# Layer 1's ReLU, bias and addition as one maximum on VectorE, in a two-layer convolution kernel on eight cores

## The chip, the cores and the metric

The kernel runs on the eight cores of one Trainium2 chip. Each core holds two of the 16 images and does the same work; nothing is exchanged. The metric is the device time of the slowest core in microseconds, and lower is better. The engines are called PE (TensorE, matrix products), DVE (VectorE), ACT (ScalarE), POOL (GpSimd) and SP (SyncE, which issues transfers) in the rows.

## What is computed

`x` has 16 images of 128 channels and 128 x 128 pixels in float32. Two layers each add something to it, and each begins with a normalisation over groups of four channels (`_gn`).

```python
# layer 0
x = x + _L0_conv_ref(_gn(x), ...)   # 1x1 to 256 channels, a 3x3 kernel per image and channel,
                                    # y * tanh(softplus(y)), 1x1 back to 128 channels
# layer 1
x = x + _L1_conv_ref(_gn(x), ...)

def _L1_conv_ref(x, freq_mask, amp_w, amp_b, phase_w, phase_b):
    xf = fftshift(fft(x, axis=1), axes=1) * freq_mask
    amp = einsum('bchw,oc->bohw', xf.real, amp_w) + amp_b
    ph = einsum('bchw,oc->bohw', xf.imag, phase_w) + phase_b
    xi = ifft(ifftshift(complex(amp, ph), axes=1), axis=1)
    return relu(real(xi))
```

The transform of layer 1 runs over the channels, so that up to its ReLU this layer is one 128 x 128 matrix and a bias on the normalised x: x + relu(L x + b). L is `lt` times the group's 1/sigma, called `lpt`; b is `lb`.

## The kernel before

**Strips.** An image is 16 strips of 8 rows (1024 elements in each of the 128 partitions), so a core has N = 32 strips, and each engine runs a list of 32 slots written by hand. Slot n of an engine holds what it does around strip n. The halves of a strip (t = 0, 1; 512 elements) are worked on singly where PSUM is involved. Semaphores tie the engines together, and each engine takes its own list strictly in order.

**Layer 0.** TensorE makes the hidden channels (`product_b`, `product_side`) and, for part of the pixels, the 3x3 convolution itself (`conv`); VectorE does the rest of the 3x3 taps for a strip: 8 taps of 1024 elements (`tap`, L1014) and 8 side taps of 512 (`side_tap`, L1027), alternating. ScalarE evacuates PSUM (`evacuate`, `evacuate_side`), makes the first tap of each row of taps (`first_tap`, `first_tap_side`), and applies Mish (`mish_conv`, `mish_taps`, `mish_side`). TensorE then makes `product_out(n, t)` into `psO`, and two slots later VectorE adds it to x in place (`residual(n - 2, t)`, L1047), with the sum for the normalisation in its accumulator; ScalarE adds the squares (`squares_1`). VectorE also splits each strip of x into two float16 parts (`cast`, L1040), early in its slot.

**Layer 1.** It begins for the first image in slot 19 (LAG1 = 19; m = n - 19 is its strip), when this image's sums are known. VectorE folds 1/sigma into `lpt` (`fold_1`, L1000). TensorE makes `layer1(m, t)` (L807) into the single bank `psL`: (m, 0) in the middle of its slot, (m, 1) near its end, with `product_side(n + 2, 1)` as the next thing in its queue. ScalarE reads the bank with ReLU and bias into a buffer (`relu(m, t)`, L488: `zt` for t = 0, `w1f`, printed as `packed`, for t = 1). GpSimd adds the buffer to x (`add`, L1215) in its next slot. TensorE's next product into `psL` waits for `relu_done`. SyncE stores a strip once both halves are `added`.

**Behind the loop.** Six halves of image 0 are left (the list LEFT); TensorE's `left(q)` (L907) spreads them over free banks, ScalarE's `left_relu` (L637) and GpSimd's `add` finish them. `left(4)` uses `psL` again, and stands in TensorE's queue ahead of the four output products of strips 30 and 31. Then come the last sums, the fold for image 1, and 16 final strips of image 1: products into three pairs of banks in turn (L935), ReLU on ScalarE (L667), addition on VectorE (L1155), store.

**Where the queues touch at the start of a slot.** VectorE's slot n begins with `side_tap(n, 1)`, which needs ScalarE's `first_tap_side(n)` (L441). Ahead of that one in ScalarE's list stand `evacuate_side(n + 1, 1)` (L424), which needs TensorE's `product_side(n + 1, 1)`, and `mish_conv(n - 1)` (L451).

Of the kernel before, what the change touches and what calls it, by code (L numbers as in the profile page):

```python
# [33 lines left out]
def conv_preact_kernel(nc, x, dft, weights, vecs, valid_m, w2_t, out):  # L34
    ctx = ExitStack()
    with ctx:  # L36
# [113 lines left out]
        relu_done = sem("relu_done")  # L150
# [41 lines left out]
        final_relu = sem("final_relu")  # L192
# [46 lines left out]
        def relu_z(t):  # L239
            return (zt[:], w1f)[t]  # L240


# [15 lines left out]
        def left_z(q):  # L258
            return (tsum[:, 0:TP], tsum[:, TP:SP], tprod[:, 0:TP], tprod[:, TP:SP],
                    y1[:, N % 2, 0:TP], y1[:, N % 2, TP:SP])[q]  # L260

# [6 lines left out]

        def final_z(s):
            return wm[:, s // 2 % 2, s % 2, :]  # L270
# [54 lines left out]
        def _(eng):  # L325
# [155 lines left out]
            def relu(m, t):  # L481
                i = m // STRIPS
                if m % STRIPS + t == 0:
                    eng.wait_ge(layer1_bias_ready, i + 1)
                eng.wait_ge(layer1_mm, 2 * m + t + 1)
                if m >= 1:
                    eng.wait_ge(added, 2 * m + t - 1)
                act(relu_z(t), psL[:], ACT.Relu, bias=lb[:, i % 2:i % 2 + 1]).then_inc(relu_done, 1)  # L488


# [68 lines left out]
            def slot(n):  # L559
# [31 lines left out]
                if m >= 1:  # L591
                    relu(m, 0)
                if n + 2 < N:
                    evacuate(n + 2, 0)
                if m == 0:
                    relu(m, 0)
# [18 lines left out]
                if m >= 0:  # L615
                    relu(m, 1)
# [9 lines left out]
            last, lb_last = N - 1, lb[:, (B - 1) % 2:(B - 1) % 2 + 1]  # L626
# [6 lines left out]

            def left_relu(q):
                m, t = LEFT[q]
                eng.wait_ge(layer1_mm, 2 * m + t + 1)
                act(left_z(q), left_bank(q), ACT.Relu, bias=lb[:, 0:1]).then_inc(relu_done, 1)  # L637
# [11 lines left out]
            left_relu(0)  # L649
            left_relu(1)  # L650
            squares_1(N - 2)
            for q in range(2, len(LEFT) - 1):
                left_relu(q)
# [5 lines left out]
            left_relu(len(LEFT) - 1)  # L659
            layer1_bias(B - 1, small_setup)  # L660
            eng.wait_ge(layer1_bias_ready, B)
            for s in range(STRIPS):
                if s >= 4:
                    eng.wait_ge(final_added, s - 3)
                for c0, c1 in final_parts(s):
                    eng.wait_ge(layer1_mm, 2 * (N - STRIPS) + 2 * s + c1 // TP)
                    act(final_z(s)[:, c0:c1], final_pair(s)[:, c0:c1], ACT.Relu, bias=lb_last).then_inc(final_relu, 1)  # L667
# [652 lines left out]
```

## Time and profile before

| | before |
|---|---|
| time, median of 3 runs | 689.57 us (689.54 to 691.36) |
| the profiled execution | 691.78 us, span of its slowest core (core 1) 690.0 us |
| spans of the eight cores | 685.4 to 690.0 us |
| granted clock of TensorE, mean of a core | 0.843 to 0.880 of full speed |
| VectorE busy | 631.4 us, 92% of the span |
| TensorE busy | 544.3 us, 79% |
| ScalarE busy | 329.8 us, 48% |
| GpSimd busy | 96.3 us, 14% |

All rows below are of core 1. A row in order of time gives start, duration (both us), engine, line and operation, the tensors written and read, their shapes, the count, and in brackets how long the engine had been idle and what ended that. In the first row of a strip of TensorE's work several matrix instructions may be merged. A float32 product of 512 columns shows as two matmul records. A group row gives count, then busy us and mean ns, then idle us.

### The profile page before, as it was taken

What the parts mean: (1) busy time and instruction counts of PE and PEld (TensorE: products, weight loads), DVE (VectorE), ACT (ScalarE), POOL (GpSimd) and SP (SyncE); (2) the same over time, 40 slices, a digit from 0 to 9 for tenths busy, and PEclk for the clock granted to TensorE, in tenths of its full rate; (3) what the DMA queues carried; (4) which work ended last, traced back from release to release, by engine and by line L of the source; (5) the groups of instructions that cost most, each with busy time, mean ns of one, the idle gap of its engine ahead of it and who ended that gap; (6) DMA issues with size and microseconds to landing.
All of it is one profiled execution on the core that took longest, in us unless ns stands there. A gap on an engine that the chain in (4) does not pass through costs nothing. (4 is left out here: it accounts for less than half of the span.)

```text
span 690.0 us, 6145 instructions; the slowest of 8 cores (685.4 to 690.0 us)
## 1 busy us (share of the span) xinstructions
PE 544.3 (79%) x2008; PEld 238.1 (35%) x2008; DVE 631.4 (92%) x766; ACT 329.8 (48%) x569; POOL 96.3 (14%) x93
## 2 busy tenths in 40 slices
PE   1058896887787778699679598898989898986796
PEld 1034343333333334244233243333333343432242
DVE  3756999999999999999999999999999999998364
ACT  1268746556555454354435444444334444422554
POOL 0412000000000002511100022221122221121400
PEclk9999898789789989888888888877878787886787
DMA  8942432222261211111111122222333330000266
GB/s 260 334 147 78 97 78 61 52 46 56 60 176 34 57 17 16 16 16 16 16 15 16 17 60 63 69 57 56 77 76 76 77 76 32 30 30 30 92 243 243
DMA packets 16815, 52.99 MB, mean 77 GB/s; under 512 B 2064, under 2 KB 2064, under 8 KB 16784
## 3 DMA queue, kind: packets, MB, share of 16 engines
q1 hardware_dynamic: 12240, 44.31, 20.2%
q0 software_dynamic: 4032, 7.34, 7.8%
q10 hardware_dynamic: 512, 0.96, 0.4%
q8 instruction: 16, 0.26, 0.2%
q14 instruction: 15, 0.12, 0.1%
HBM read 43.16 MB, written 16.78 MB: 87 GB/s over the span
## 5 line engine op out<-in xcount | busy, mean ns | idle before, releaser
L1014 DVE SCALAR_TENSOR_TENSOR y<-xh,vectors,y 128x1024 f32<-128x1024 f32 x224 | 300.3, 1341 | 0.0
L1027 DVE SCALAR_TENSOR_TENSOR ys<-side,vectors,ys 128x512 f32<-128x512 f32 x256 | 198.0, 774 | 0.2 <-ACT ys L441 0.2
L796 PE MATMUL psO<-wm,packed 128*128 128x512 f32 x256 | 135.5, 659 | 1.5 <-DVE X L1047 1.5
L744 PE MATMUL psA<-hi,w2p 128*128 128x512 f16 (+5 forms) x324 | 115.4, 411 | 0.0
L744 PE MATMUL psA<-hi,wa 128*128 128x512 f16 (+5 forms) x324 | 110.8, 396 | 2.8 <-POOL wa L1190 2.8
L479 ACT ACTIVATE wm<-X 128x1024 f32<-128x1024 f32 x31 | 32.8, 1057 | 109.5 <-DVE X L1047 109.5
L455 ACT ACTIVATE wm<-y 128x1024 f32<-128x1024 f32 x31 | 32.8, 1057 | 96.2 <-DVE y L1014 96.2
L796 PEld LDWEIGHTS psO<-wm,packed 128*128 128x128 f32 x256 | 53.5, 211 | 54.8 <-issue 49.6
L744 PE MATMUL psA<-lo,w2p 128*128 128x512 f16 (+4 forms) x162 | 63.4, 410 | 0.0
L744 PE MATMUL psA<-lo,wa 128*128 128x512 f16 (+4 forms) x162 | 61.0, 396 | 0.0
L432 ACT ACTIVATE tsum<-xh,vectors 128x1024 f32<-128x1024 f32 x32 | 36.7, 1148 | 42.1 <-DVE y L1014 42.1
L774 PE MATMUL psB<-hi,wb 128*128 128x512 f16 x44 | 21.7, 493 | 42.9 <-DVE lo L1040 42.9
L1203 POOL DMA_DIRECT2D hi<-in_x_dram x28 | 15.6, 557 | 263.6 <-PE psA L744 263.6
L1047 DVE SCALAR_TENSOR_TENSOR X<-psO,vectors,X 128x512 f32<-128x512 f32 x64 | 47.2, 737 | 5.0 <-PE psO L796 5.0
L744 PEld LDWEIGHTS psA<-hi,w2p 128*128 128x128 f16 x324 | 33.9, 109 | 46.7 <-issue 36.7
L744 PEld LDWEIGHTS psA<-hi,wa 128*128 128x128 f16 x324 | 33.0, 107 | 45.8 <-issue 25.8
L1014 DVE SCALAR_TENSOR_TENSOR y<-xh,vectors,tsum 128x1024 f32<-128x1024 f32 x32 | 40.7, 1271 | 0.0
L1215 POOL TENSOR_TENSOR X<-X,packed 128x512 f32<-128x512 f32 x13 | 23.5, 1807 | 98.7 <-ACT packed L488 98.7
L411 ACT ACTIVATE xh<-psB,vectors 128x512 f32<-128x512 f32 x44 | 29.9, 682 | 11.8 <-PE psB L776 11.8
L1155 DVE TENSOR_TENSOR X<-X,wm 128x1024 f32<-128x1024 f32 (+1 forms) x17 | 19.6, 1161 | 17.0 <-ACT wm L667 17.0
L1040 DVE TENSOR_TENSOR lo<-X,hi 128x1024 f16<-128x1024 f32 x28 | 33.9, 1210 | 0.0
L807 PE MATMUL psL<-X,lpt 128*128 128x512 f32 x52 | 31.7, 697 | 2.2 <-ACT packed L488 1.4
(215 smaller groups left out, 684.8 us busy)
## 6 DMA issues: line engine op xcount, KB each, us to landing
X<-in_x_dram SPq DMA_DIRECT2D x48, 512.0 KB, 4.8
out_dram<-X SPq DMA_DIRECT2D x31, 512.0 KB, 2.7
hi<-in_x_dram POOLq DMA_DIRECT2D x28, 256.0 KB, 5.0
X<-in_w_t_dram SPq DMA_DIRECT2D x2, 640.0 KB, 20.1
X<-in_w_t_dram SPq DMA_DIRECT2D x2, 512.0 KB, 20.7
packed<-in_weights_dram ACTq DMA_DIRECT2D x1, 640.0 KB, 12.2
out_dram<-X SPq DMA_DIRECT2D x2, 256.0 KB, 3.3
wm<-in_dft_dram ACTq DMA_DIRECT2D x1, 256.0 KB, 4.7
```

The source lines that it names most:

```text
L411: act(xh[:, r0:r0 + 4, 1:1 + W], ps, ACT.Identity, bias=b1).then_inc(hidden_ready, 1)
L432: act(rows_of(tsum[:]), xh[:, 8 * j:8 * j + 8, 0:W], ACT.Copy, scale=kk[i % 2][:, TAPS:TAPS + 1]).then_inc(tap_first, 1)
L455: act(wm[:, n % 2, 1, :], tap_y(n), ACT.Mish).then_inc(mish_done, 1)
L479: act(wm[:, n % 2, 0, :], strip(n), ACT.Square, accum_out=sq1[:, s:s + 1]).then_inc(x1_squared, 1)
L744: last = mm(o[:, r:r + q, 0:cols], w, src[:, at:at + q, SIDE + dx - 1:SIDE + dx - 1 + cols], start=(tap == ORDER[0] and w is wh and src is ...
L796: last = mm(psO[:, t, :], woutt[:, h, :], wm[:, n % 2, h, t * TP:(t + 1) * TP], start=(h == 0), stop=(h == 1))
L807: mm(psL[:], lpt[:], half(m, t), start=True, stop=True).then_inc(layer1_mm, 1)
L1014: V.scalar_tensor_tensor(out=rows_of(tap_y(n)), in0=xh[:, 8 * j + dy:8 * j + dy + 8, dx:dx + W], scalar=kk[i % 2][:, TAPS + k:TAPS + k + 1 ...
L1027: V.scalar_tensor_tensor(out=side_y(n), in0=side[:, 8 * j + dy:8 * j + dy + 8, dx:dx + SIDE], scalar=kk[i % 2][:, k:k + 1], in1=side_y(n), ...
L1040: V.tensor_tensor(lo[:, 8 * j:8 * j + 8, :], rows_of(strip(n)), hi[:, 8 * j:8 * j + 8, :], ALU.subtract).then_inc(lo_ready, 1)
L1047: V.scalar_tensor_tensor(out=half(n, t), in0=psO[:, t, :], scalar=boutp[:, 0:1], in1=half(n, t), op0=ALU.add, op1=ALU.add, accum_out=sum1[ ...
L1215: P.tensor_tensor(half(m, t), half(m, t), z, ALU.add).then_inc(added, 1)
```

## The change

ReLU(z + b) + x is max(z + b + x, x). The identity is added to `lpt` when 1/sigma is folded in, so that the product gives z + x directly. What is left is max(z + x + b, x): one SCALAR_TENSOR_TENSOR on VectorE that reads the bank in PSUM and x, and writes x (`finish`). ScalarE's ReLUs and GpSimd's additions of layer 1 are gone, in the loop, in the LEFT list and in the final strips. Semaphores `relu_done` and `final_relu` are gone; TensorE waits for `added` and `final_added` in their place.

```diff
 # VectorE, fold_1
-                V.tensor_scalar(lpt[:], lt[:], st["1"]["r"], None, ALU.mult).then_inc(layer1_folded, 1)
+                V.scalar_tensor_tensor(out=lpt[:], in0=lt[:], scalar=st["1"]["r"], in1=ident,
+                                       op0=ALU.mult, op1=ALU.add).then_inc(layer1_folded, 1)
...
 # VectorE, new
+            def finish(m, t, bank):
+
+                i = m // STRIPS
+                if m % STRIPS + t == 0:
+                    eng.wait_ge(layer1_bias_ready, i + 1)
+                eng.wait_ge(layer1_mm, 2 * m + t + 1)
+                V.scalar_tensor_tensor(out=half(m, t), in0=bank, scalar=lb[:, i % 2:i % 2 + 1], in1=half(m, t),
+                                       op0=ALU.add, op1=ALU.max).then_inc(added, 1)
...
 # VectorE, in slot(n), after tap(n, 1)
+                if m >= 1:
+                    finish(m - 1, 1, psL[:])
...
 # after residual(n - 2, 1)
+                if m >= 1:
+                    finish(m, 0, psL[:])
...
 # at the slot's end
+                if m == 0:
+                    finish(m, 0, psL[:])
...
 # TensorE, layer1
                 if m + t >= 1:
-                    eng.wait_ge(relu_done, 2 * m + t)
+                    eng.wait_ge(added, 2 * m + t)
...
 # TensorE, behind the loop
-            eng.wait_ge(relu_done, LEFT[0][0] * 2)
+            eng.wait_ge(added, LEFT[0][0] * 2)
             left(4)
...
 # VectorE, final strips
-                    eng.wait_ge(final_relu, s + 1 + c0 // TP)
-                    V.tensor_tensor(strip(m)[:, c0:c1], strip(m)[:, c0:c1], final_z(s)[:, c0:c1],
-                                    ALU.add).then_inc(final_added, 1)
+                    eng.wait_ge(layer1_mm, 2 * m + c1 // TP)
+                    if s == 0:
+                        eng.wait_ge(layer1_bias_ready, B)
+                    V.scalar_tensor_tensor(out=strip(m)[:, c0:c1], in0=final_pair(s)[:, c0:c1],
+                                           scalar=lb[:, (B - 1) % 2:(B - 1) % 2 + 1], in1=strip(m)[:, c0:c1],
+                                           op0=ALU.add, op1=ALU.max).then_inc(final_added, 1)
...
 # ScalarE: relu, left_relu and the final ReLUs removed; GpSimd: add removed
```

The order of instructions on VectorE where slot 19 ends and slot 20 begins (`y` rows are taps, `ys` rows side taps, the `lo` row is the cast), before:

```order
L1014 SCALAR_TENSOR_TENSOR y<-xh,vectors,y 128x1024
L1027 SCALAR_TENSOR_TENSOR ys<-side,vectors,ys 128x512
L1014 SCALAR_TENSOR_TENSOR y<-xh,vectors,y 128x1024
L1027 SCALAR_TENSOR_TENSOR ys<-side,vectors,ys 128x512
L1040 TENSOR_TENSOR lo<-X,hi 128x1024
L1014 SCALAR_TENSOR_TENSOR y<-xh,vectors,tsum 128x1024
L1027 SCALAR_TENSOR_TENSOR ys<-side,vectors,ys 128x512
```

And with the change, the same place:

```order
L982 SCALAR_TENSOR_TENSOR ys<-side,vectors,ys 128x512
L969 SCALAR_TENSOR_TENSOR y<-xh,vectors,y 128x1024
L1011 SCALAR_TENSOR_TENSOR X<-psL,vectors,X 128x512
L982 SCALAR_TENSOR_TENSOR ys<-side,vectors,ys 128x512
L995 TENSOR_TENSOR lo<-X,hi 128x1024
L969 SCALAR_TENSOR_TENSOR y<-xh,vectors,tsum 128x1024
L1011 SCALAR_TENSOR_TENSOR X<-psL,vectors,X 128x512
```

Two finishes (L1011) have come in: finish(0, 0) as the last instruction of slot 19, finish(0, 1) after the first tap of slot 20.

TensorE's list has the same instructions in the same order as before. What it waits for near the end of its slot 19 reads thus with the change (the `psL` row is `layer1(0, 1)`, the three rows below it are `product_side(21, 1)`, then slot 20 begins); before, the `psL` row had relu_done in place of added:

```order
L698 MATMUL psA<-hi,w2p 128x63
L761 MATMUL psL<-X,lpt 128x512 [waits added]
L741 MATMUL psB<-hi,wb 128x260 [waits hidden_ready]
L742 MATMUL psB<-lo,wb 128x260
L743 MATMUL psB<-hi,wb 128x260
L698 MATMUL psA<-hi,w2p 128x512 [waits lo_ready,mish_done]
```

What moved is the wait alone: these products now stand behind an instruction of VectorE instead of one of ScalarE.

VectorE behind the loop, with the change (L1011 are finishes, L1002 residuals; before, only the four residuals stood here, in one row). The first row is the last tap:

```order
L969 SCALAR_TENSOR_TENSOR y<-xh,vectors,y 128x1024
L1011 SCALAR_TENSOR_TENSOR X<-psL,vectors,X 128x512
L1011 SCALAR_TENSOR_TENSOR X<-psB,vectors,X 128x512 x2
L1002 SCALAR_TENSOR_TENSOR X,vectors<-psO,vectors,X 128x512
L1011 SCALAR_TENSOR_TENSOR X<-psS,vectors,X 128x512
L1002 SCALAR_TENSOR_TENSOR X,vectors<-psO,vectors,X 128x512
L1011 SCALAR_TENSOR_TENSOR X<-psA,vectors,X 128x512
L1011 SCALAR_TENSOR_TENSOR X<-psL,vectors,X 128x512
L1002 SCALAR_TENSOR_TENSOR X,vectors<-psO,vectors,X 128x512 x2
```

The `psL` row right after the last tap is finish(12, 1); TensorE's `left(4)` now waits for it.

## Rows read from the trace of the kernel before

**Rows 1.** Head of the page: busy us, share of the span, instructions.

```profile
span 690.0 us, 6145 instructions; the slowest of 8 cores (685.4 to 690.0 us)
PE 544.3 (79%) x2008; PEld 238.1 (35%) x2008; DVE 631.4 (92%) x766; ACT 329.8 (48%) x569; POOL 96.3 (14%) x93
```

**Rows 2.** Taps and side taps by line: duration ns as min/median/max.

```profile
L1014 DVE SCALAR_TENSOR_TENSOR y<-xh,vectors,y x224: 1264/1271/2300, 63.0 to 634.3; 128x1024 f32<-128x1024 f32 x112
...
L1027 DVE SCALAR_TENSOR_TENSOR ys<-side,vectors,ys x256: 728/737/1568, 60.6 to 633.6; 128x512 f32<-128x512 f32 x128
```

**Rows 3.** Groups of VectorE, 402 to 636 us: busy us, mean ns | idle.

```profile
L1014 DVE SCALAR_TENSOR_TENSOR y<-xh,vectors,y 128x1024 f32<-128x1024 f32 x87 | 125.9, 1448 | 0.0
L1027 DVE SCALAR_TENSOR_TENSOR ys<-side,vectors,ys 128x512 f32<-128x512 f32 x99 | 79.5, 803 | 0.0
```

**Rows 4.** VectorE in order of time: start us, duration us, line.

```profile
395.30 0.28 DVE L1000 TENSOR_SCALAR lpt<-lt,vectors 128x128 f32<-128x128 f32 x1
...
462.71 2.30 DVE L1014 SCALAR_TENSOR_TENSOR y<-xh,vectors,y 128x1024 f32<-128x1024 f32 x1
...
486.64 1.21 DVE L1040 TENSOR_TENSOR lo<-X,hi 128x1024 f16<-128x1024 f32 x1
...
505.56 1.21 DVE L1040 TENSOR_TENSOR lo<-X,hi 128x1024 f16<-128x1024 f32 x1
...
509.75 0.73 DVE L1047 SCALAR_TENSOR_TENSOR X<-psO,vectors,X 128x512 f32<-128x512 f32 x1
...
510.42 1.29 DVE L1027 SCALAR_TENSOR_TENSOR ys<-side,vectors,ys 128x512 f32<-128x512 f32 x1
```

**Rows 5.** GpSimd in order of time: its additions beside those taps, and the last.

```profile
462.10 1.82 POOL L1215 TENSOR_TENSOR X<-X,packed 128x512 f32<-128x512 f32 x1 [7.97 <-ACT packed L488]
...
509.89 1.26 POOL L1215 TENSOR_TENSOR X<-X,zt 128x512 f32<-128x512 f32 x1 [7.35 <-ACT zt L488]
...
648.03 1.26 POOL L1215 TENSOR_TENSOR X<-X,y 128x512 f32<-128x512 f32 x1 [3.10 <-ACT y L637]
```

**Rows 6.** All engines in order of time where layer 1 begins.

```profile
403.57 1.10 PE L807 MATMUL psL<-X,lpt 128*128 128x512 f32 x2
...
405.31 0.49 ACT L424 ACTIVATE side<-psB,vectors 128x260 f32<-128x260 f32 x1
...
406.14 0.75 ACT L441 ACTIVATE ys<-side,vectors 128x512 f32<-128x512 f32 x1
...
410.03 0.74 DVE L1027 SCALAR_TENSOR_TENSOR ys<-side,vectors,ys 128x512 f32<-128x512 f32 x1
```

**Rows 7.** TensorE in order of time, after waits and in the run of work.

```profile
449.80 0.61 PE L774 MATMUL psB<-hi,wb 128*128 128x512 f16 x1 [3.20 <-DVE lo L1040]
...
455.54 0.50 PE L744 MATMUL psA<-hi,w2p 128*128 128x512 f16 x1
...
525.74 0.44 PE L774 MATMUL psB<-hi,wb 128*128 128x512 f16 x1 [1.18 <-DVE lo L1040]
...
532.33 0.43 PE L744 MATMUL psA<-hi,w2p 128*128 128x512 f16 x1
...
630.76 2.07 PE L907 MATMUL psL<-X,lpt 128*128 128x512 f32 x2 [5.68 <-ACT packed L488]
```

**Rows 8.** VectorE's last tap, and ScalarE's last ReLU, in order of time.

```profile
634.27 1.27 DVE L1014 SCALAR_TENSOR_TENSOR y<-xh,vectors,y 128x1024 f32<-128x1024 f32 x1
...
684.66 0.69 ACT L667 ACTIVATE wm<-psO,vectors 128x512 f32<-128x512 f32 x1 [0.30 <-PE psO L935]
```

**Rows 9.** The chain that ended last: start us, us, what.

```profile
632.84 9.95 PE psO L796 x16
...
648.04 1.34 DVE lpt L1000
...
653.69 1.81 PE psA L935 x4
...
657.32 2.10 PE psO L935 x4
```

More of the change, by code:

```diff
@@ L149, in conv_preact_kernel @@
         layer1_mm = sem("layer1_mm")
-        relu_done = sem("relu_done")
         added = sem("added")
@@ L191, in conv_preact_kernel @@
         final_added = sem("final_added")
-        final_relu = sem("final_relu")
         CONSTS = 3
@@ L479, in squares_1 @@
                 act(wm[:, n % 2, 0, :], strip(n), ACT.Square, accum_out=sq1[:, s:s + 1]).then_inc(x1_squared, 1)
[L481 to L488, printed above, removed]
             eng.dma_start(wm[:, 1, 0, 0:4 * C], dft).then_inc(consts_in, 16)
@@ L623, in _ @@
                 slot(n)
-            last, lb_last = N - 1, lb[:, (B - 1) % 2:(B - 1) % 2 + 1]
+            last = N - 1
             def tile(t):
@@ L632, in tile @@
                 act(side_mish(last)[:, rows], side_y(last)[:, rows], ACT.Mish).then_inc(mish_done, 1)
[L634 to L637, printed above, removed]
             def last_squares(t):
@@ L648, in _ @@
                 tile(t)
-            left_relu(0)
-            left_relu(1)
             squares_1(N - 2)
-            for q in range(2, len(LEFT) - 1):
-                left_relu(q)
             for t in range(2):
@@ L658, in _ @@
             root("1", B - 1)
-            left_relu(len(LEFT) - 1)
             layer1_bias(B - 1, small_setup)
[L661 to L667, printed above, removed]
         @block.tensor
@@ L921, in _ @@
             group_moments("1", B - 1, small_setup)
-            eng.wait_ge(relu_done, LEFT[0][0] * 2 + 1)
+            eng.wait_ge(added, LEFT[0][0] * 2 + 1)
             left(5)
@@ L929, in _ @@
                 if s == 2:
-                    eng.wait_ge(relu_done, 2 * (N - STRIPS))
+                    eng.wait_ge(added, 2 * (N - STRIPS))
                 if s >= 3:
-                    eng.wait_ge(final_relu, s - 2)
+                    eng.wait_ge(final_added, s - 2)
                 pair = final_pair(s)
@@ L1078, in slot @@
             def slot(n):
-                b, s = n // STRIPS, n % STRIPS
+                b, s, m = n // STRIPS, n % STRIPS, n - LAG1
                 build = b < B - 1
@@ L1135, in slot, with finish_left @@
                 tap(n, 8)
+                if m == 0:
+                    finish(m, 0, psL[:])
             for n in range(N):
                 slot(n)
+            def finish_left(q):
+                m, t = LEFT[q]
+                finish(m, t, left_bank(q))
+            finish(N - LAG1 - 1, 1, psL[:])
+            finish_left(0)
+            finish_left(1)
             residual(N - 2, 0)
+            finish_left(2)
             residual(N - 2, 1)
+            finish_left(3)
+            finish_left(4)
             for t in range(2):
@@ L1150, in _ @@
             scaled_means("1", B - 1)
+            finish_left(5)
             for s in range(STRIPS):
@@ L1211, in cast @@
                                 ALU.subtract).then_inc(lo_ready, 1)
-            def add(m, t, z):
-                eng.wait_ge(relu_done, 2 * m + t + 1)
-                P.tensor_tensor(half(m, t), half(m, t), z, ALU.add).then_inc(added, 1)
             eng.wait_ge(consts_in, 16 * CONSTS)
@@ L1227, in slot @@
             def slot(n):
-                b, s, m = n // STRIPS, n % STRIPS, n - LAG1
+                b, s = n // STRIPS, n % STRIPS
                 build = b < B - 1
-                if m >= 1:
-                    for t in range(2):
-                        add(m - 1, t, relu_z(t))
                 if 1 <= n < N - 3:
@@ L1251, in _ @@
                 slot(n)
-            for t in range(2):
-                add(N - LAG1 - 1, t, relu_z(t))
-            for q, (m, t) in enumerate(LEFT):
-                add(m, t, left_z(q))
 def _layout(inputs):
```

13 lines of the change are left out of this document (removed).

## The prediction

> **What bounds the kernel now.** I read the head of the profile page first: VectorE is busy 92% of the span, TensorE 79% [rows 1]. The instruction groups of 402 to 636 us, with layer 1 under way, then show no idle time ahead of VectorE's taps [rows 3]: the missing 8% lies outside the strip loop. So in the loop every microsecond on VectorE counts, and a microsecond taken from ScalarE or TensorE counts only if VectorE waits for it. After the loop this turns round: the chain of waits runs over TensorE, with the strips' output products from 632.84 us and the final products to the end [rows 9].
>
> Next I read how long VectorE's own instructions take. A tap of 128x1024 has a median of 1271 ns but a maximum of 2300, a side tap 737 and 1568 [rows 2]. In the stretch with layer 1 the means are 1448 and 803 ns [rows 3]. The rows in time order show the cause: the tap that starts at 462.71 us takes 2.30 us, while GpSimd's addition started at 462.10; the side tap at 510.42 takes 1.29 us beside an addition that started at 509.89 [rows 4, 5]. The residual at 509.75, the same operation with one operand in PSUM, lies beside that addition and takes 0.73 us. GpSimd's two additions therefore cost VectorE 2.30 - 1.27 = 1.03 and 1.29 - 0.74 = 0.55, together 1.58 us in each slot. A slot is 505.56 - 486.64 = 18.92 us from cast to cast [rows 4], so 17.34 without them.
>
> **What the change takes from VectorE.** 26 additions fall into the loop. From the means over 402 to 636 us: 87 taps x (1448 - 1271) = 15.4 us, 99 side taps x (803 - 737) = 6.5 us, together 21.9 [rows 2, 3]; from 13 slots at 1.58 it is 20.5, and more in the first and last slot, where both additions met a 1024 tap (2 x 1.03 each): 21.5. I take 21.6. Six more additions stand behind the loop; one of them overlaps the fold of `lpt`.
>
> **What it adds to VectorE.** 25 finishes in the loop, each a SCALAR_TENSOR_TENSOR 128x512 from PSUM and X, the residual's form without its accumulator. The residual starts at 509.75 and the next instruction at 510.42: 0.67 us of the engine [rows 4]. 25 x 0.665 = 16.6 us. The fold with the identity has two tensor operands instead of one; between 512 and 1024 elements the form costs (1271 - 737)/512 = 1.04 ns per element [rows 2], so some 340 ns at 128 against 280 for the old fold at 395.30 [rows 4]: +0.1. Balance on VectorE in the loop: -21.6 + 16.6 + 0.1 = -4.9 us; a slot becomes 17.34 + 1.33 = 18.67 us instead of 18.92.
>
> The Trainium skill weighs in against such a change (Perfetto Trace Analysis, section Optimizing Scalar/DVE Operations): with a saturated VectorE, moving work off to ScalarE or even GpSimd may pay, though the two share a read port. By its first half alone this step would read +16.6; rows 2 to 5 say -4.9, which fits its second half.
>
> **The first new wait: entry to layer 1.** The second product of a strip, `layer1(m,1)`, now waits in TensorE's queue for `added` in place of `relu_done`, and behind it stands `product_side(n+2,1)`. In slot 19 the first finish is VectorE's last instruction. So: finish(0,0) ends only where slot 19 ends, 410.03 - 2.06 (no stalls) + 0.1 + 0.74 = 408.8 us, while TensorE ran this product at 403.57 before [rows 6]. The product then starts after a wait of 5 us. How fast? After 5.68 us of idle time two matmul records of this form took 2.07 us (630.76, the lower of the two clock levels, 1.2 GHz), against 1.10 at 403.57 [rows 6, 7]. Taking the slow case: 408.9 + 2.1, side product 0.7, so 411.6; then ScalarE's side evacuation, Mish and first side tap, 405.31 to 406.14 + 0.75 = 1.58 us [rows 6]: 413.3. The first side tap of VectorE's slot 20 needs exactly that result. VectorE is ready at 408.7: a stall of **+4.6 us**, once (3.3 if the product runs at the full level).
>
> **The following slots.** `layer1(m,0)` now waits for finish(m-1,1), which ends 3.75 us into VectorE's slot. Before, the wait of TensorE stood a few matmuls later, at the product that needs the cast, and the idle time (3.20 us at 449.80, 1.18 at 525.74) is the same stock of slack, only moved [rows 7]. From the finish to VectorE's next slot: product 1.05, output product 2.1, then the work that ran from 525.74 to 532.33, 6.6, and ScalarE's 1.6 [rows 6, 7]: 3.75 + 11.35 = 15.1 us of 18.67, so 3.5 us are spare. After 3.20 us of idle time the slow pace lasted from 449.80 to 455.54 [rows 7]; at half the pace that costs at most 2.9 us, and still fits. I take 0. In slot 20 itself TensorE begins at 411.6 and its output product ends near 418, against VectorE's residual at 418.8: 0 to 0.3. Loop end: 634.27 + 1.27 = 635.54 before [rows 8]; 635.54 - 4.9 + 4.6 = 635.2.
>
> **The second new wait: the tail.** Before, `left(4)` waited for a ReLU until 630.76 [rows 7]; TensorE ran it at the slow level and then the four output products of strips 30 and 31 without a gap, 632.84 to 642.79 [rows 9]: it had begun 2.7 us before VectorE left the loop. Now `left(4)` needs finish(12,1), the first instruction behind the loop: 635.2 + 0.74 = 636.0. Then 1.05 for `left(4)` and 4 x 2.10 (pace of four matmul records [rows 9]): 645.45, against 642.79. **+2.7 us**, nothing hidden, since sums, moments, fold and all final products follow in one chain. The other pace in the rows is 1.81 [rows 9], for which it is 0.9 + 4 x 1.81, so +1.3; I keep that as the lower bound.
>
> **What the tail gets back.** The fold took 1.34 us at 648.04 and 0.28 at 395.30 [rows 4, 9]; at 648.03 GpSimd began its last addition [rows 5]. Without it about 0.34: -1.0. The final 16 strips run at TensorE's 2.10 us [rows 9]; ScalarE's ReLU lay beside it, and VectorE's finish of 1.27 us fits below 2.10, so the pace stays. Only the last half strip is shortened: ReLU from 684.66 (0.69) [rows 8] and an addition of about the same length (a side tap of that size takes 0.74 [rows 2]) become one finish of 0.74: -0.7, and -0.8 with the hand-over. ScalarE's 26 ReLUs in the loop lay in idle time: 0.
>
> **Sum.** -21.6 + 16.6 + 0.1 + 4.6 + 2.7 - 1.0 - 0.8 = +0.6; counting the loop from its ends (up to 0.3 in slot 20) +0.9. Profiled span 690.0 becomes 690.9. That execution took 691.78 us in all, above the median of 689.57; on the median: 689.6 + 0.9 = **690.5 us**. The gain on VectorE is there, and the two waits use it up.
>
> **Rivals.**
> A. The waits are smaller (faster). TensorE runs at the full level at both places: -1.3 at the entry, up to -1.4 behind the loop: 687.8; if something let slot 20 start on time, -4.6: 685.9. For: other rows show 1.10 us for the product. Against: the row after 5.68 us of idle time is slow [rows 7].
> B. TensorE doesn't recover in slot 20 (slower). Its place is slot 20, where it starts some 10 us later than before relative to VectorE. If the slow level lasted through the convolution and the output product, these end at 421.8 instead of 418, and VectorE's residual waits 3 us; lasting the whole slot it would delay slot 21 by 6.5 more. It decides from the point where the slow stretch outlasts about 6 us from 408.9, near the 5.7 of the row after a wait [rows 7]. 693.5 to 700.
> C. VectorE's long taps have another cause than GpSimd's additions, and stay: 690.5 + 21.6 = 712. Against: the long ones in the rows have an addition beside them, and the median of all 224 taps, 1271, is within 7 ns of the minimum [rows 2, 4, 5].
> D. The finish is dearer than the residual, for instance as long as a 2-operand SBUF form; these are 737 to 803 ns [rows 2, 3], so at most 25 x 0.07 = +1.7: inside the range.
>
> **Chances.** Forecast 0.60; A 0.14; B and smaller losses of its kind 0.22; C 0.02; others 0.02. One measurement tells about 0.3%, 2.1 us, from no change: faster means below 687.5, slower above 691.6. The forecast's own spread (clock level at the entry, 1.3; in the tail, 1 to 2; slot 20, 0.3 and more) puts a little of it on either side: faster 0.16, same 0.56, slower 0.28. Range 687.0 to 693.8: A's first form and B's lower end are in it.
>
> **What would show it.** The maximum of the taps after 410 us back at 1.28 us; slots 18.7 us apart; 25 finishes of about 0.74; one wait of VectorE of 3.3 to 4.8 us on ScalarE's first side tap near 409 us; TensorE's waits moved to the layer 1 product with VectorE as releaser; the last residual starting about 10 us after VectorE's last tap instead of 7; the second fold near 0.34 us; the final pace unchanged. I am wrong if taps stay long, if that wait is missing, or if VectorE waits in every slot.

## The result, and the profile after

| | before | changed |
|---|---|---|
| median of 20 runs each, us | 690.31 | 691.29 |
| lowest and highest, us | 688.84 to 691.36 | 690.35 to 694.24 |
| ratio, 95% interval | 1 | 1.0017 (1.0009 to 1.0025) |
| profiled execution, us | 691.78 | 690.96 |
| its span on the slowest core, us | 690.0 | 689.2 |

The changed kernel is slower by 0.17%, some 1.2 us of 690 (the medians are 1.0 us apart). That is inside the 0.3% that the prediction counts as no change. The forecast was 690.5 us, +0.9.

The two profiled executions had different clocks: the mean granted clock of the cores is 0.843 to 0.880 before and 0.896 to 0.920 after. The 20 executions of the changed kernel all lie at this higher level but for one die in one of them; the clocks of the 20 of the kernel before are not on record. So the spans aren't subtracted from each other here; what counts is the length of each stretch of work, and the timed ratio.

All rows of the changed kernel in this section are of core 2, its slowest, where nothing else is said. The head of the page, with the busy time of each engine, against [rows 1]:

```profile
span 689.2 us, 6060 instructions; the slowest of 8 cores (685.4 to 689.2 us)
PE 513.2 (74%) x2008; PEld 227.4 (33%) x2008; DVE 630.7 (92%) x798; ACT 296.2 (43%) x520; POOL 49.8 (7%) x61
```

VectorE has 32 more instructions and is busy for the same time. GpSimd lost half of its work, ScalarE 34 us, and none of it shows in the result. TensorE has as many instructions as before; that it is busy for 31 us less goes with the higher granted clock.

Durations by source line (ns: min/median/max, first and last start): taps, finishes, and the fold of `lpt`. The first line answers to [rows 2].

```profile
L969 DVE SCALAR_TENSOR_TENSOR y<-xh,vectors,y x224: 1264/1274/1284, 63.7 to 634.3; 128x1024 f32<-128x1024 f32 x112
...
L1011 DVE SCALAR_TENSOR_TENSOR X<-psL,vectors,X x27: 732/737/746, 408.6 to 643.2; 128x512 f32<-128x512 f32 x27
...
L954 DVE SCALAR_TENSOR_TENSOR lpt<-lt,vectors,packed x2: 345/348/351, 395.9 to 650.8; 128x128 f32<-128x128 f32 x2
```

The longest tap was 2300 ns and is now 1284. VectorE's groups between 402 and 636 us (busy us, mean ns, idle before), against [rows 3]:

```profile
L969 DVE SCALAR_TENSOR_TENSOR y<-xh,vectors,y 128x1024 f32<-128x1024 f32 x88 | 111.8, 1270 | 0.0
L982 DVE SCALAR_TENSOR_TENSOR ys<-side,vectors,ys 128x512 f32<-128x512 f32 x99 | 72.9, 736 | 4.4 <-ACT ys L428 4.4
L1011 DVE SCALAR_TENSOR_TENSOR X<-psL,vectors,X 128x512 f32<-128x512 f32 x26 | 19.2, 737 | 0.0
```

The mean tap falls from 1448 to 1270 ns and the mean side tap from 803 to 736. The finish is new. And there is idle time where there was none: 4.4 us, in one piece. The engines in order of time show where (start us, duration us; in brackets the idle time before it and its releaser). VectorE:

```profile
408.64 0.74 DVE L1011 SCALAR_TENSOR_TENSOR X<-psL,vectors,X 128x512 f32<-128x512 f32 x1
413.81 0.75 DVE L982 SCALAR_TENSOR_TENSOR ys<-side,vectors,ys 128x512 f32<-128x512 f32 x1 [4.43 <-ACT ys L428]
...
419.32 0.75 DVE L1002 SCALAR_TENSOR_TENSOR X<-psO,vectors,X 128x512 f32<-128x512 f32 x1
...
433.14 1.22 DVE L995 TENSOR_TENSOR lo<-X,hi 128x1024 f16<-128x1024 f32 x1
...
451.80 1.22 DVE L995 TENSOR_TENSOR lo<-X,hi 128x1024 f16<-128x1024 f32 x1
```

TensorE at the same place:

```profile
409.43 2.08 PE L761 MATMUL psL<-X,lpt 128*128 128x512 f32 x2 [5.76 <-DVE X L1011]
411.30 0.43 PE L741 MATMUL psB<-hi,wb 128*128 128x260 f16 x1
...
413.91 0.46 PE L698 MATMUL psA<-hi,w2p 128*128 128x64 f16 x2
...
415.98 1.88 PE L750 MATMUL psO<-wm,packed 128*128 128x512 f32 x4
```

Read the two together. finish(0,0) starts at 408.64 as the last instruction of slot 19. TensorE has stood for 5.76 us by then, and its product takes 2.08 us, the lower clock level (1.2 GHz), where the same two records took 1.10 before [rows 6]. Behind it come the side product and ScalarE's part of the side path, and VectorE goes on at 413.81. At 413.91 TensorE is back at its upper level (2.4 GHz), its output product ends at 417.86, and the residual at 419.32 waits for nothing. From cast to cast a slot takes 451.80 - 433.14 = 18.66 us, against 18.92 [rows 4].

VectorE's last tap starts at 634.30 and ends at 635.57, before 634.27 and 635.54 [rows 8]: the loop has given back to the wait nearly all that it gained. Counted from the end of the fold (396.22, before 395.58) the loop takes 239.4 us against 240.0; without the wait it would be 234.9, a gain of 5.0. On all eight cores of the changed kernel it takes 239.3 or 239.4 us with one wait of 4.4, and on those of the kernel before 239.3 to 240.0. The tail, all engines, in order of time:

```profile
630.05 2.07 PE L761 MATMUL psL<-X,lpt 128*128 128x512 f32 x2 [4.22 <-DVE X L1011]
631.92 3.62 PE L861 MATMUL psB<-X,lpt 128*128 128x512 f32 x4
635.33 1.34 PE L861 MATMUL psS<-X,lpt 128*128 128x512 f32 x2
635.50 0.73 DVE L1011 SCALAR_TENSOR_TENSOR X<-psL,vectors,X 128x512 f32<-128x512 f32 x1
636.51 1.02 PE L861 MATMUL psA<-X,lpt 128*128 128x512 f32 x2
637.36 1.02 PE L861 MATMUL psL<-X,lpt 128*128 128x512 f32 x2
638.22 7.32 PE L750 MATMUL psO<-wm,packed 128*128 128x512 f32 x16
645.59 0.75 DVE L1002 SCALAR_TENSOR_TENSOR X<-psO,vectors,X 128x512 f32<-128x512 f32 x1 [0.98 <-PE psO L750]
```

`left(4)` is the product at 637.36. finish(12,1), which the prediction had it wait for, ran at 635.50 and was over at 636.23, and TensorE has no gap anywhere between 630.05 and the end of the output products. What is late is the whole row: `layer1(12,1)` at 630.05, after 4.22 us of waiting for finish(12,0), at the lower level, and with it the left products behind. The last residual starts 10.0 us after the last tap, against 642.81 - 635.54 = 7.3 before.

The other cores of the same execution show that the two waits lie close together. On core 5 layer1(12,1) took 1.12 us, TensorE was through with the left products early, and stood before `left(4)` until finish(12,1) was over:

```profile
633.95 0.74 DVE L1011 SCALAR_TENSOR_TENSOR X<-psL,vectors,X 128x512 f32<-128x512 f32 x1
...
634.75 1.12 PE L861 MATMUL psL<-X,lpt 128*128 128x512 f32 x2 [1.68 <-DVE X L1011]
```

On cores 0, 1, 4 and 6 `left(4)` also starts 0.05 us after the end of finish(12,1), but TensorE arrives there at most some 0.15 us earlier. On cores 2, 3 and 7 it arrives 1.1 to 1.2 us late. From the last tap to the last residual the eight cores take 8.7 to 10.2 us, half of them 8.8 or less; the eight cores before take 5.0 to 7.3, and core 1, whose rows the prediction uses, is the longest of them. Core by core the tail therefore costs more than the two slowest cores say: 9.05 against 5.6 us in the middle of the eight, +3.4.

In the final stage the chain still runs over TensorE's products:

```profile
665.18 2.10 PE psO L889 x4
667.28 2.10 PE psA L889 x4
...
679.85 1.72 PE psA L889 x4
681.57 1.73 PE psB L889 x4
683.33 1.94 DVE X L1138 x2
```

2.10 us as before [rows 9], with some rows of 1.72: in this execution more clock was granted now and then. From the end of the fold to the end of the span it is 689.2 - 651.2 = 38.0 us, before 690.0 - 649.4 = 40.6. Most of these 2.6 us are the clock and not the change (q1, below, times the change there at 1.25), which is why the profiled execution looks faster than before and the timed runs don't. The changed kernel on a chip with a lower clock (`a0_changed` below) has 2.10 us nearly throughout.

### The profile page after: what moved, and what is told of

It reads as the page before. It is cut to its first block, busy times and chain, and to the rows that moved or that the text cites. A ratio compares the mean times of both kernels' runs of the same rounds, so it can differ in the third digit from the quotient of the medians.

```text
span 689.2 us, 6060 instructions; the slowest of 8 cores (685.4 to 689.2 us)
## 1 busy us (share of the span) xinstructions
PE 513.2 (74%) x2008; PEld 227.4 (33%) x2008; DVE 630.7 (92%) x798; ACT 296.2 (43%) x520; POOL 49.8 (7%) x61
## 4 chain that ended last, share of the span: by engine, by line
DVE 52%; issue 14%; PE 8%; ACT 1%; POOL 1%; DVEq 0%; ACTq 0%; POOLq 0%
DVE y L969 22%; DVE ys L982 18%; DVE X L1002 5%; DVE lo L995 4%; DVE X L1011 2%; PE psO L889 2%; PE psA L889 1%; PE psB L889 1%; PE psO L750 1%; PE psL L761 1%; PE psB L861 0%; POOL vectors L1159 0%; PE psA L698 0%; POOL vectors L1164 0%; DVE X L1138 0%
## 5 line engine op out<-in xcount | busy, mean ns | idle before, releaser
L969 DVE SCALAR_TENSOR_TENSOR y<-xh,vectors,y 128x1024 f32<-128x1024 f32 x224 | 285.3, 1274 | 0.0
L982 DVE SCALAR_TENSOR_TENSOR ys<-side,vectors,ys 128x512 f32<-128x512 f32 x256 | 192.4, 751 | 5.0 <-ACT ys L428 4.9
L750 PE MATMUL psO<-wm,packed 128*128 128x512 f32 x256 | 125.6, 617 | 2.1 <-DVE X L1002 2.1
L698 PE MATMUL psA<-hi,w2p 128*128 128x512 f16 (+5 forms) x324 | 103.2, 371 | 0.0
L761 PE MATMUL psL<-X,lpt 128*128 128x512 f32 x52 | 36.0, 780 | 48.8 <-DVE X L1011 48.7
L750 PEld LDWEIGHTS psO<-wm,packed 128*128 128x128 f32 x256 | 50.4, 199 | 51.0 <-issue 45.8
L698 PE MATMUL psA<-lo,w2p 128*128 128x512 f16 (+4 forms) x162 | 57.0, 370 | 0.0
L1002 DVE SCALAR_TENSOR_TENSOR X<-psO,vectors,X 128x512 f32<-128x512 f32 x64 | 47.4, 740 | 3.9 <-PE psO L750 3.9
L698 PEld LDWEIGHTS psA<-hi,w2p 128*128 128x128 f16 x324 | 31.2, 101 | 38.6 <-issue 14.2
L1023 DVE BATCH_NORM_STATS2 wm<-X 128x6 f32<-128x512 f32 x32 | 20.5, 685 | 15.5 <-DMA X<-in_x_dram 15.5
L761 PEld LDWEIGHTS psL<-X,lpt 128*128 128x128 f32 x52 | 9.2, 216 | 60.3 <-DVE X L1011 59.8
```

The lines of the kernel that those rows point to most:

```text
L698: last = mm(o[:, r:r + q, 0:cols], w, src[:, at:at + q, SIDE + dx - 1:SIDE + dx - 1 + cols], start=(tap == ORDER[0] and w is wh and src is ...
L750: last = mm(psO[:, t, :], woutt[:, h, :], wm[:, n % 2, h, t * TP:(t + 1) * TP], start=(h == 0), stop=(h == 1))
L761: mm(psL[:], lpt[:], half(m, t), start=True, stop=True).then_inc(layer1_mm, 1)
L969: V.scalar_tensor_tensor(out=rows_of(tap_y(n)), in0=xh[:, 8 * j + dy:8 * j + dy + 8, dx:dx + W], scalar=kk[i % 2][:, TAPS + k:TAPS + k + 1 ...
L982: V.scalar_tensor_tensor(out=side_y(n), in0=side[:, 8 * j + dy:8 * j + dy + 8, dx:dx + SIDE], scalar=kk[i % 2][:, k:k + 1], in1=side_y(n), ...
L1002: V.scalar_tensor_tensor(out=half(n, t), in0=psO[:, t, :], scalar=boutp[:, 0:1], in1=half(n, t), op0=ALU.add, op1=ALU.add, accum_out=sum1[ ...
```

## The experiments

The experiments ran in three groups, and each ratio is against the kernel before in the same group: 686.68 us (median) for n1 to n4 and 685.8 for p1 to p3, both on one chip, 692.17 for a0, t1, q1 and n5 on another. Differences in us are of medians. The changed kernel itself ran only in the third group. Where n1 to n4 and p3 are set against it, its +1.2 us of the main result is used, to about 1 us; the lengths of stretches in the traces are the surer measure, and are given beside it. In these comparisons "loop" is the time from the end of the first fold to the end of the last tap, "tail" the time from there to the start of the last residual.

### GpSimd's additions and VectorE's long taps

**p1_tiny_add**, the kernel before, its additions cut to one column. It leaves out 511 of every 512 columns of image 0's layer 1, and so its result is not that of the reference:

```diff
-                P.tensor_tensor(half(m, t), half(m, t), z, ALU.add).then_inc(added, 1)
+                P.tensor_tensor(half(m, t)[:, 0:1], half(m, t)[:, 0:1], z[:, 0:1], ALU.add).then_inc(added, 1)
```

> The kernel before with GpSimd's additions cut from 512 columns to one, everything else kept, ReLU on ScalarE and all waits too; most of image 0's addition of layer 1 is left out. Theory (VectorE's long taps are caused by these additions): no tap over 1.3 us after 400 us, slots 17.4 us long, the loop 21 to 22 us shorter, the second fold 1 us shorter, so 22 to 23 us below the kernel before, near 667.5. Rival (the long taps come from something else that begins with layer 1, such as ScalarE's ReLU or the stores): taps of 2.3 us stay and the time moves by under 2 us.

Measured: 665.14 us, ratio 0.9699 (0.9646 to 0.9752), -20.7 us. The casts of VectorE in order of time:

```profile
409.33 1.22 DVE L1040 TENSOR_TENSOR lo<-X,hi 128x1024 f16<-128x1024 f32 x1
426.67 1.22 DVE L1040 TENSOR_TENSOR lo<-X,hi 128x1024 f16<-128x1024 f32 x1
```

The slot is 17.34 us, the prediction's number for a slot without stalls, and the longest of the 224 taps is 1303 ns. The loop (from the end of the first fold to the end of the last tap) takes 218.4 us on every core, against 239.3 to 240.0 in the kernel before, and no long tap is left: the stalls were GpSimd's additions. Rival C (another cause of the long taps) is out. In all the gain is 1.3 to 2.3 us less than the 22 to 23 expected; the tail took 6.6 us in the middle of its eight cores, against 5.6 before, which takes back part of it.

**p2_spare_add**, the changed kernel with as many additions of the old size put back on GpSimd, with a result that nobody reads, and **p3_spare_fill**, the same with a fill of the same tile:

```diff
+                if n >= LAG1 + 1:
+                    for t in range(2):
+                        k = 2 * (n - LAG1 - 1) + t
+                        eng.wait_ge(layer1_mm, k + 1)
+                        if k > 0:
+                            eng.wait_ge(spare, k)
+                        P.tensor_tensor(zt[:], w1f, packed[:, 0:TP], ALU.add).then_inc(spare, 1)
```

In p3 the last line is `P.memset(zt[:], 0.0).then_inc(spare, 1)`.

> The changed kernel with 24 additions of 512 columns put back on GpSimd, from two constant SBUF operands into a spare buffer, each started by layer 1's product and read by nobody. Theory (two-operand taps on VectorE and a GpSimd instruction that reads SBUF exclude each other for as long as the GpSimd instruction runs): taps stretched to 1.8 to 2.5 us again, 0.5 to 1.1 us for each addition, 13 to 26 us above the changed kernel, likely 20. Rival (VectorE was held up by the data, since it and GpSimd both touch X): no change, since these additions touch no tensor of VectorE's.

> As p2_spare_add, but a fill with a constant in place of the addition, so that GpSimd writes 512 columns of SBUF and reads none. If the exclusion is about GpSimd's reads, as the Trainium skill says in SBUF - State Buffer, section Who interferes with whom, the taps keep 1.27 us and the time stays within 1 us of the changed kernel. If any GpSimd access to SBUF holds VectorE up, the taps are stretched by the fill's own length, some 0.3 to 1 us each, 24 times.

Measured: p2 706.36 us, ratio 1.0283 (1.0241 to 1.0325), +20.6 us; p3 687.55 us, ratio 1.0048 (1.0013 to 1.0083), +1.7 us, 0.5 us from the changed kernel, but with a wide interval: six of its ten executions took 686.2 to 687.6 us and four 693.3 to 693.9. The loop settles it: 239.3 to 239.4 us on all cores of p3, as in the changed kernel, and 256.5 to 259.1 in p2. p2, GpSimd and VectorE in order of time:

```profile
439.60 1.25 POOL L1217 TENSOR_TENSOR zt<-packed 128x512 f32<-128x512 f32 x1 [7.05 <-PE psL L762]
...
448.92 1.72 POOL L1217 TENSOR_TENSOR zt<-packed 128x512 f32<-128x512 f32 x1 [8.06 <-PE psL L762]
```

```profile
439.16 0.74 DVE L1003 SCALAR_TENSOR_TENSOR X<-psO,vectors,X 128x512 f32<-128x512 f32 x1
...
439.83 1.58 DVE L983 SCALAR_TENSOR_TENSOR ys<-side,vectors,ys 128x512 f32<-128x512 f32 x1
...
449.43 1.75 DVE L983 SCALAR_TENSOR_TENSOR ys<-side,vectors,ys 128x512 f32<-128x512 f32 x1
```

p3, the same engines:

```profile
445.54 0.53 POOL L1217 MEMSET zt<- 128x512 f32 x1 [8.91 <-PE psL L762]
```

```profile
444.87 1.28 DVE L970 SCALAR_TENSOR_TENSOR y<-xh,vectors,y 128x1024 f32<-128x1024 f32 x1
...
446.07 0.74 DVE L983 SCALAR_TENSOR_TENSOR ys<-side,vectors,ys 128x512 f32<-128x512 f32 x1
```

Additions with no connection to the data bring the loss back, 0.7 to 0.8 us of the loop for each of the 24: side taps of 1.58 and 1.75 us instead of 0.74. A fill at the same points leaves the tap beside it at 1.28 us. The residual, whose other operand lies in PSUM, stays at 0.74 beside GpSimd's addition of 439.60. So it isn't that GpSimd works, but that it reads SBUF while VectorE has two operands there. The Trainium skill says the same (SBUF — State Buffer, section Who interferes with whom): a VectorE instruction with two inputs in SBUF contends with a GpSimd instruction that reads SBUF, not with one that only writes it, and one with at most one SBUF input, outside the modes that use both ports, does not contend. The rows here agree, for the addition (1.58 and 1.75 us), the fill (1.28) and the PSUM operand (0.74).

### The wait at the entry

**n1_finish_early**, finish(0,0) taken from the end of VectorE's slot 19 to the place that finish(m,0) has in all other slots:

```diff
-                if m >= 1:
+                if m >= 0:
                     finish(m, 0, psL[:])
...
                 tap(n, 8)
-                if m == 0:
-                    finish(m, 0, psL[:])
```

**n2_side_first**, `product_side(21,1)` ahead of `layer1(0,1)` in TensorE's queue:

```diff
-                if m >= 0:
+                if m >= 1:
                     layer1(m, 1)
...
                     product_side(n + 2, 1)
+                if m == 0:
+                    layer1(m, 1)
```

> The changed kernel with one move: finish(0,0) leaves the end of VectorE's slot 19 and takes the place behind residual(17,1) that it has in every later slot. Theory (a stall of 4.4 us because product_side(21,1) stands behind a product that waits for this finish): VectorE's wait on ScalarE's first side tap near 409 us is gone, TensorE runs layer1(0,1) near 404 us at 1.1 us instead of 2.08, and the time falls by 4.4 us against the changed kernel, to about 687 (3 us below the kernel before). Rival (slot 20 is late for another reason, for instance TensorE's slower pace alone, and VectorE would wait at the next place anyway): less than 1.5 us of it is gained.

> The changed kernel with product_side(21,1) ahead of layer1(0,1) in TensorE's slot 19, the finish left where it is. It takes away only the queueing, not TensorE's late start. Theory: the wait on the first side tap is gone, VectorE begins slot 20 near 409.4, but TensorE begins its slot 20 only near 411.4, so its output product ends near 417.9 where VectorE's residual is ready near 414.9: a new wait of about 3 us at the residual, and a net gain of only 1 to 2 us against the changed kernel. Rival (the queueing alone costs the 4.4 us): the full 4.4 us are gained and no wait stands at the residual.

Measured: n1 682.47 us, ratio 0.9930 (0.9909 to 0.9951), so -4.2 us against before and some -5.4 against the changed kernel. n2 685.5 us, 0.9980 (0.9951 to 1.0008): -1.2, an interval that includes no change, and some -2.4. By the traces n1's loop takes 234.8 us on all cores and so gains 4.5 on the changed kernel's 239.4, the size of the wait; n2's takes 237.1 to 238.1 and gains 1.3 to 2.3. In n1 TensorE's product stands where it stood before the change, at the upper level, and the 4.4 us before `ys` are gone:

```profile
404.46 1.12 PE L761 MATMUL psL<-X,lpt 128*128 128x512 f32 x2
```

In n2 the same wait comes out at another place. TensorE, then VectorE:

```profile
409.26 2.07 PE L761 MATMUL psL<-X,lpt 128*128 128x512 f32 x2 [4.94 <-DVE X L1013]
```

```profile
409.12 0.74 DVE L984 SCALAR_TENSOR_TENSOR ys<-side,vectors,ys 128x512 f32<-128x512 f32 x1
...
417.84 0.75 DVE L1004 SCALAR_TENSOR_TENSOR X<-psO,vectors,X 128x512 f32<-128x512 f32 x1 [3.13 <-PE psO L750]
```

The side path is saved, VectorE starts its slot at once, and 8.7 us later it waits 3.13 us for the output product: TensorE had begun just as late. Here the stall isn't cured by changing the order behind it, but by giving TensorE the finish earlier. The wait stands where rival B would have put one, but by another cause: TensorE began late, and no slow stretch lasted through the slot.

### The wait in the tail

**t1_left4_late**, `left(4)` alone moved behind the four output products (and its finish behind the residuals):

```diff
-            eng.wait_ge(added, LEFT[0][0] * 2)
-            left(4)
             for t in range(2):
...
                 product_out(N - 1, t)
+            eng.wait_ge(added, LEFT[0][0] * 2)
+            left(4)
```

**n3_tail**, output products moved ahead of the work that waits for finishes (VectorE's order changed to match):

```diff
                 conv(n, slice(7, TAPS))
+                if n == N - 1:
+                    product_out(N - 2, 0)
...
+            product_out(N - 2, 1)
             eng.wait_ge(hidden_ready, 4 * N)
...
-            eng.wait_ge(added, LEFT[0][0] * 2)
-            left(4)
-            for t in range(2):
-                product_out(N - 2, t)
             for t in range(2):
                 product_out(N - 1, t)
+            eng.wait_ge(added, LEFT[0][0] * 2)
+            left(4)
```

> The changed kernel with left(4) alone moved behind the four output products (and its finish behind the residuals). The prediction named the wait of left(4) for finish(12,1) as what holds the output products up. If that is so, TensorE starts them about 636.5 us at the latest, 1.7 us or more earlier, and the time falls by 1.7 us or more. The theory from the trace of the changed kernel: TensorE is late already, since layer1(12,1) waits for finish(12,0) and the LEFT products behind it run at the lower clock level, and reaches left(4) only after finish(12,1) is done; then only the length of left(4) itself is gained, 0.9 us.

> The changed kernel with another order behind the loop: the output products of strip 30 ahead of layer 1's last product and the LEFT products, those of strip 31 ahead of left(4), and VectorE's residuals in that order. Theory (TensorE's output products are held up behind layer 1 products that wait for VectorE's finishes): the last residual starts about 5.5 us after VectorE's last tap instead of 10, everything behind it moves by 4.5 to 5 us, and the time falls by as much against the changed kernel, to about 686.5. Rival (the tail is bound by sums, moments and fold, whatever TensorE's order): under 1 us.

> The changed kernel as it is, timed beside the kernel before in the same call as the next three, as their baseline. By the sum of the prediction it stands 0.9 us above the kernel before; 0 to 2 us agrees with it.

Measured: a0_changed 694.28 us, ratio 1.0035 (1.0022 to 1.0048), +2.1 us, just outside the 0 to 2 expected. t1, on the same chip, 693.61 us, 1.0022 (1.0013 to 1.0032): 0.7 us less than a0. n3 683.55 us, 0.9949 (0.9927 to 0.9971): -3.1 against before, some -4.3 against the changed kernel. TensorE in the tail of a0:

```profile
630.76 1.93 PE L761 MATMUL psL<-X,lpt 128*128 128x512 f32 x2 [4.22 <-DVE X L1011]
...
637.96 8.52 PE L750 MATMUL psO<-wm,packed 128*128 128x512 f32 x16
```

t1:

```profile
635.33 1.22 PE L861 MATMUL psA<-X,lpt 128*128 128x512 f32 x2
636.38 8.58 PE L750 MATMUL psO<-wm,packed 128*128 128x512 f32 x16
```

n3:

```profile
637.45 3.60 PE L750 MATMUL psO<-wm,packed 128*128 128x512 f32 x8
641.09 0.75 DVE L1003 SCALAR_TENSOR_TENSOR X<-psO,vectors,X 128x512 f32<-128x512 f32 x1 [0.30 <-PE psO L750]
```

With `left(4)` and its semaphore out of the way, t1 gains 0.7 us, about what `left(4)` itself takes. The two intervals overlap, so the times alone don't exclude the 1.7 us or more that the prediction's path called for; the traces are clearer. On a0's slowest core `left(4)` starts at 636.99, 0.05 us after finish(12,1) has ended, but the products in front of it keep TensorE busy until then but for some 0.15 us. Taking the last semaphore away gains next to nothing as long as the row ahead of it is late.

n3 takes half of the output products out of the late row; its last residual starts 5.7 us after the last tap (634.12 + 1.27). Against the 10.0 of the main result that is 4.3, but on this chip n1, whose tail is the changed kernel's, has 8.75 us on every core and n3 5.2 to 5.9: the order gains 2.8 to 3.5 us there, less than the 4.5 to 5 expected.

### The final strips alone, and both repairs

**q1_final_only**, the kernel before, with the identity in the second fold and the maximum in the 16 final strips only:

```diff
+                if i == B - 1:
+                    V.scalar_tensor_tensor(out=lpt[:], in0=lt[:], scalar=st["1"]["r"], in1=ident,
+                                           op0=ALU.mult, op1=ALU.add).then_inc(layer1_folded, 1)
...
-                    eng.wait_ge(final_relu, s + 1 + c0 // TP)
-                    V.tensor_tensor(strip(m)[:, c0:c1], strip(m)[:, c0:c1], final_z(s)[:, c0:c1],
-                                    ALU.add).then_inc(final_added, 1)
...
+                    V.scalar_tensor_tensor(out=strip(m)[:, c0:c1], in0=final_pair(s)[:, c0:c1],
+                                           scalar=lb[:, (B - 1) % 2:(B - 1) % 2 + 1], in1=strip(m)[:, c0:c1],
+                                           op0=ALU.add, op1=ALU.max).then_inc(final_added, 1)
```

> The kernel before with the change in the 16 final strips alone (identity folded in for image 1 only, one finish on VectorE per strip, no ReLU on ScalarE); loop and LEFT list stay as before. Theory: the pace of these strips is TensorE's, so only the last half strip is shortened: 0.8 us below the kernel before. GpSimd's last addition still meets the fold, whose operands are now two, so it keeps its 1.3 us or so. Rival (ScalarE's hand-over is on the path of each strip): some tenths of a microsecond for each, 3 us or more in all.

Measured: 690.92 us, ratio 0.9983 (0.9974 to 0.9993), -1.25 us. The chain of waits:

```profile
656.27 2.10 PE psB L928 x4
658.37 2.10 PE psO L928 x4
```

TensorE's pace is untouched, so only the end gains; the forecast of -0.8 lies within the interval (-0.5 to -1.8). The fold in this kernel still takes 1.39 us, beside GpSimd's last addition, where it takes 0.35 in the changed kernel: that -1.0 belongs to the removed addition and not to the maximum.

q1 has the loop and the tail of the kernel before, and ran on the chip of a0, the same core being the slowest in both. Its last tap and last residual:

```profile
635.36 1.27 DVE L1011 SCALAR_TENSOR_TENSOR y<-xh,vectors,y 128x1024 f32<-128x1024 f32 x1
...
642.88 0.75 DVE L1044 SCALAR_TENSOR_TENSOR X<-psO,vectors,X 128x512 f32<-128x512 f32 x1 [1.15 <-PE psO L789]
```

From the end of the one to the start of the other it is 6.25 us, where a0 takes 10.2: on one chip the tail costs +4.0 us on the slowest core, and +4.3 in the middle of the eight (5.5 against 9.9).

**n4_both** is n1 and n3 together; **n5_both_again** is the same kernel in the third group, beside a0.

> The changed kernel with both: finish(0,0) early and the new order behind the loop. Theory: the two waits are independent, so the gains add: 9 us below the changed kernel, near 682, some 8 us (1.1%) below the kernel before. Rival (one wait hides the other, or a faster VectorE makes TensorE the bound): clearly less than the sum of the two single runs.

> n4_both once more beside the changed kernel on the same chip: 8.5 to 9 us below a0_changed, and clear of the kernel before by about 1.1%. If the two waits were not independent, less than the 4.4 and 4.6 us of the single moves together.

Measured: n4 679.06 us, ratio 0.9889 (0.9848 to 0.9931), -7.6 us. n5 684.94 us, 0.9893 (0.9878 to 0.9908), -7.2 against before and -9.3 against a0 beside it. The single gains add up: by the traces of the first group 4.5 for the loop and 2.8 to 3.5 for the tail, 7.3 to 8.0 together, where n4 has the same loop as n1 (234.8 us) and the same tail as n3 (5.2 to 5.9). n4's 7.6 below the kernel before leaves next to nothing for the changed kernel's own loss: an estimate from these runs is that on this chip it would stand within 0.5 us of the kernel before. n5 beats the kernel before by 1.1% and the changed kernel by 1.3%.

## Why the prediction was right, and where it wasn't

- **Stalls gone, -21.6.** Right. p1's loop is 20.9 to 21.6 us shorter (-20.7 in all) and its slot takes 17.34 us; p2 put +20.6 - 1.2 = 19.4 us back with 24 additions at slightly other places.
- **25 finishes, +16.6; slot 18.67.** Right: 0.737 us each, as long as the residual, and a slot of 18.66. p1 and the changed kernel differ in the slot by 18.66 - 17.34 = 1.32, and the prediction had 1.33.
- **Fold, -1.0.** Right: 0.348 us against 1.34. **End, -0.8.** Right within 0.5: -1.25 in q1, with an interval that holds both.
- **Entry, +4.6.** Right in place, cause and size: 4.43 us by the trace, and 4.5 by n1's loop. It was right to take the slow form of the product, 2.08 us, as all eight cores show it.
- **Following slots, 0.** Right: the waits of TensorE moved to the layer 1 product (48.7 us in 22 pieces behind VectorE's finish), and VectorE shows no wait in the loop but the one at 413.81. Rival B stayed away, by 1.5 us: the output product of slot 20 ended at 417.86 and the residual began at 419.32. No core shows a second wait. It was nearer than core 2 says, though: from the start of the slow product TensorE was back at the upper level after 4.0 to 4.9 us on five cores and after 6.0 to 6.2 us on the other three, where the output product ended 0.7 to 0.9 us ahead of the residual; the prediction let B begin at about 6.
- **Tail, +2.7.** On the two slowest cores the size holds (10.0 - 7.3 = 2.7), and the step fails. The output products ended at 645.54 where 645.45 was forecast, but the step "now `left(4)` needs finish(12,1)", followed by 1.05 us and 4 x 2.10, isn't what happened there. finish(12,1) was over at 636.23, and TensorE reached `left(4)` only at 637.36, since it had waited 4.22 us for finish(12,0) further ahead and then ran its layer 1 and left products slowly. So `left(4)` began 1.4 us later than forecast (636.0), and the four output products took 7.3 us instead of 8.4. Two errors of about 1 us cancelled: that the size came out is luck. The mistake was to look at the last semaphore ahead of the output products only. The earlier one, ahead of `layer1(12,1)`, had put 8 us of TensorE's work behind it (630.05 to 638.22). The forecast wait isn't absent from the kernel: on five of the eight cores `left(4)` starts right behind finish(12,1), yet on four of these TensorE had only just arrived, and removing the wait (t1) gained no more than `left(4)` itself. Against q1 on one chip the whole tail costs 4.0 us rather than 2.7; part of the low forecast is that it was set against the core with the longest tail of the kernel before.
- **Rivals.** A (smaller waits) is out at the entry by the 4.43 us. Behind the loop its condition came true in part, since the output products ran at 1.83 us for four records, near its 1.81, but the late row took that back. C is out by p1. D needed a finish dearer than the residual, and the two are equal (737 and 736 ns).
- **Sum.** +0.9 forecast, +1.2 and, in a0, +2.1 measured. Of the -5.0 us that VectorE gains in the loop and -1.8 or so after it, 4.4 go to the entry and 2.7 to 4.0 to the tail, by the trace and the chip. n1, n3 and n4 show that both waits are matters of order and not of the maximum itself.

What isn't settled: the share of the clock. The changed kernel's ratio differs between the main result and the third group (1.0017 and 1.0035, with intervals that touch only at 1.0022 to 1.0025), and by the estimate above it would be nearer 1 on the chip of the first group, which granted the most clock. In the tail the output products ran at 1.83 us for four records on the slowest core of the one trace of the changed kernel and 2.09 on that of the other, which would account for 1.0 us of it, but no run forced the one pace or the other with the rest unchanged. Nor is it known whether the 20 timed executions of the kernel before had the clock of those of the changed kernel.

## What to carry to other kernels

Before work goes from a helper engine to a saturated one, add what the helper costs it: here 26 additions of 1.3 to 1.8 us on an otherwise idle GpSimd cost VectorE 21 us, more than the 17 us for doing them itself. Then follow the result that other engines wait for: put on a saturated engine, it comes as late as that engine's order says, so its first and its last use need a place of their own in the order. And in a queue that runs into the tail look at every new wait from the earliest on, not only at the last one, since everything behind it is late as well; and read more than one core before a difference of a few microseconds is believed.

## What the runs showed of the chip that was not expected

- At the entry TensorE's first fp32 product took 2.07 or 2.08 us after waits of 5.0 to 6.4 us, on all eight cores of the changed kernel. In the tail the length of the wait did not tell the pace: after 4.22 us it took 1.50 us on core 1, 1.82 on core 4 and 2.07 on core 2, and after 3.68 us 1.13 on core 0.
- The kernel before took 686.7 and 685.8 us on one chip, with a granted clock of 0.91 as the median of its cores, and 692.2 us on another, with 0.86. That 1% is larger than the effect of this change, so only ratios within a group were used. Much of it lies behind the second fold, where TensorE's products set the pace: from there to the end n1 took 34.2 to 35.5 us on the first of these chips, and q1 37.4 to 40.6 on the other.
- GpSimd's fill of 128x512 fp32 took 0.53 us and cost VectorE nothing, while an addition on the same tile (1.25 to 1.72 us) cost a side tap 0.84 and 1.01 us, most of the 1.0 and 1.2 us by which the two overlapped.
